# Last two groups of a four-layer transformer stack: expert sums on VectorE, the last group's slices first, the end by parts

## The diff under test

For the two last groups (6 and 7) the expert sums of a tile are made by VectorE alone (`summed`): eight operations of 128x128, each straight from PSUM and each with its expert's weight as a scalar per partition, in two chains, and one addition of the two. One tile of group 7 (tile 3, whose products come first) is weighted by ScalarE in eight operations and folded by GpSimd as before. From k 11 on, group 6's slices stand 6 or 7 steps later, and within a step the later group goes first. For group 7 the mean square is made by VectorE, and GpSimd keeps only the power; two of the four tiles' RMS scaling move to VectorE; the last LayerNorm is done in two halves by VectorE, with GpSimd's power in between, and each half is stored by its own DMA. In the steps from 197 on the expert products go round seven banks instead of four.

```diff
         POST_SLICES = 18
         LAST_STEPS = POST_AT[-1] + POST_SLICES
+        def post_at(g, k):
+
+            return POST_AT[g] + k + ((7 if k < 13 else 6) if g == NG - 2 and k > 10 else 0)
+
         def post_slices(step):
-            return [(g, step - POST_AT[g]) for g in range(NG) if 0 <= step - POST_AT[g] < POST_SLICES]
+            return [(g, k) for g in reversed(range(NG)) for k in range(POST_SLICES) if post_at(g, k) == step]
+
+        def tile_of(g, k):
+
+            return (3, 0, 1, 2)[k - 9] if g == NG - 1 else k - 9
+
+
+        SUMMED_AT_ONCE = NG - 2
+
+        def is_shared(g, j):
+            return g == NG - 1 and j == 3
...
             def next_1(step):
                 ring_1[0] += 1
+                if step >= POST_AT[NG - 1]:
+                    return (3, 4, 5, 6, 0, 1, 2)[ring_1[0] % 7]
                 return 3 + ring_1[0] % 4
...
                     banks.lend(i, s["xo_h"], g + 1)
                 if k == 6:
                     pe.wait_ge(s["hn0"], 24 + g + 1)
+                    if g == NG - 1:
+                        pe.wait_ge(s["hd_h"], 1)
                     turned(room(i), lambda j: quarter(unit(6 + g % 2), j), s["th_h"])
                     banks.lend(i, s["hb_h"], g + 1)
...
                     banks.lend(i, s["lc_h"], g + 1)
                 if 9 <= k < 13:
                     pe.wait_ge(s["w_we"], 16)
+                    j = tile_of(g, k)
                     for half in range(2):
                         i = next_1(step)
-                        pe.matmul(room(i), quarter(cf(HB, g), k - 9),
+                        pe.matmul(room(i), quarter(cf(HB, g), j),
                                   wE[:, 4 * half:4 * half + 4, :].rearrange("p e c -> p (e c)"),
                                   start=True, stop=True).then_inc(s["mo_h"], 1)
-                        banks.lend(i, s["mx_h"], 8 * g + 2 * (k - 9) + half + 1)
-                        bank_of["post", g, k, half] = i
+                        if is_shared(g, j):
+                            banks.lend(i, s["ma_h"], half + 1)
+                        else:
+                            banks.lend(i, s["mx_h"], 8 * g + 2 * j + half + 1)
+                        bank_of["post", g, j, half] = i
+                        turn_of["experts", g, j, half] = 8 * g + 2 * (k - 9) + half + 1
             guard_1(0)
...
                 dve.tensor_tensor(o, four(p3[:, :, 0:8]), four(rc).to_broadcast([128, 4, 4, 8]),
                                   ALU.mult).then_inc(s["at2"], 1)
+            def summed(g, j, comb):
+
+                xa, other = xa_tile(4 * g + j), SHARE[g % 2][:, 128 * j:128 * j + 128]
+                own.wait()
+                for n in range(4):
+                    for half in range(2):
+                        e = 4 * half + n
+                        p = quarter(bank(bank_of["post", g, j, half]), n)
+                        if n == 0:
+                            dve.wait_ge(s["mo_h"], turn_of["experts", g, j, half])
+                        else:
+                            own.wait(0 if n == 3 and half else 1)
+                        if n == 0 and half:
+                            ins = dve.tensor_scalar(other, p, comb[:, j, e:e + 1], None, ALU.mult)
+                        else:
+                            ins = dve.scalar_tensor_tensor((xa, other)[half], p, comb[:, j, e:e + 1],
+                                                           (xa, other)[half], ALU.mult, ALU.add)
+                        if n == 3:
+                            ins.then_inc(s["mx_h"], 1)
+                        else:
+                            own.done(ins)
+                dve.wait_ge(s["mx_h"], 8 * g + 2 * j + 2)
+                own.done(dve.tensor_tensor(xa, xa, other, ALU.add))
+
+            def squares_last():
+
+                s4 = slice(4 * (NG - 1), 4 * NG)
+                R, m = rs[0], mv[0]
+                dve.wait_ge(s["st0"], 24 + NG)
+                then(R[:, s4, 3], m[:, s4, 0], m[:, s4, 0], ALU.mult)
+                dve.scalar_tensor_tensor(R[:, s4, 5], R[:, s4, 3], 1e-6, m[:, s4, 1], ALU.add, ALU.add).then_inc(s["rd_h"], 1)
+
+            def last_norm(first):
+
+                g = NG - 1
+                s2 = slice(4 * g + first, 4 * g + first + 2)
+                R, m = rs[1], mv[1]
+                if first:
+                    dve.wait_ge(s["xs_h"], 4 * SUMMED_AT_ONCE + 1)
+                own.wait()
+                for i in (4 * g + first, 4 * g + first + 1):
+                    own.done(dve.bn_stats(st[:, i, :], xa_tile(i)))
+                for i in (4 * g + first, 4 * g + first + 1):
+                    own.wait(1)
+                    own.done(dve.bn_aggr(m[:, i, :], st[:, i, :]))
+                own.wait()
+                dve.tensor_scalar(R[:, s2, 5], m[:, s2, 1], 1e-5, None, ALU.add).then_inc(s["rd_h"], 1)
+                for i in (4 * g + first, 4 * g + first + 1):
+                    own.done(dve.tensor_scalar(xa_tile(i), xa_tile(i), m[:, i, 0:1], None, ALU.subtract))
+
+            def last_sum(first):
+                g = NG - 1
+                own.wait()
+                dve.wait_ge(s["rs1"], 16 + g + first // 2 + 1)
+                for i in (4 * g + first, 4 * g + first + 1):
+                    ins = dve.scalar_tensor_tensor(X[:, i, :], xa_tile(i), rs[1][:, i, 0:1], X[:, i, :], ALU.mult, ALU.add)
+                    if i % 2:
+                        ins.then_inc(s["xl_h"], 1)
+
             def post_h(g, k):
                 if k == 1:
...
                 if k == 2:
                     dve.wait_ge(s["xo_h"], g + 1)
                     stats(g, xa_tile, "h")
+                    if g == NG - 1:
+                        squares_last()
+                if k == 5 and g == NG - 1:
+                    dve.wait_ge(s["rs0"], 24 + g + 1)
+                    dve.wait_ge(s["th_h"], g - 1)
+                    for j in range(2):
+                        ins = dve.tensor_scalar(quarter(unit(6 + g % 2), j), xa_tile(4 * g + j),
+                                                rs[0][:, 4 * g + j, 0:1], None, ALU.mult)
+                    ins.then_inc(s["hd_h"], 1)
                 LG, comb, top, s0, s1, s2, s3 = [part_h(g, 32 * q, 8) for q in range(7)]
                 c0, c1, c2, c3, left, need = [part_h(g, 224 + 4 * q, 1) for q in range(6)]
...
                     own.wait()
                     own.done(dve.reciprocal(c3, c2))
                     then(s1, s0, comb, ALU.mult)
-                    then(comb, s1, c3.to_broadcast([128, 4, 8]), ALU.mult)
-                if 9 <= k < 13:
+                    if g < NG - 1:
+                        then(comb, s1, c3.to_broadcast([128, 4, 8]), ALU.mult)
+                    else:
+                        dve.tensor_tensor(comb, s1, c3.to_broadcast([128, 4, 8]), ALU.mult).then_inc(s["mc_h"], 1)
+                        dve.wait_ge(s["mc_h"], 1)
+                if 9 <= k < 13 and g >= SUMMED_AT_ONCE:
+                    if not is_shared(g, tile_of(g, k)):
+                        summed(g, tile_of(g, k), comb)
+                elif 9 <= k < 13:
                     j = k - 9
                     z = SHARE[j % 2].rearrange("p (a e c) -> p a e c", a=2, e=4)
                     if 4 * g + j >= 2:
                         dve.wait_ge(s["xs_h"], 4 * g + j - 1)
                     for half in range(2):
                         dve.wait_ge(s["mo_h"], 8 * g + 2 * j + half + 1)
-                        p = bank(bank_of["post", g, k, half]).rearrange("p (e c) -> p e c", e=4)
+                        p = bank(bank_of["post", g, j, half]).rearrange("p (e c) -> p e c", e=4)
                         dve.tensor_tensor(z[:, half, :, :], p,
                                           comb[:, j, 4 * half:4 * half + 4].unsqueeze(2).to_broadcast([128, 4, 128]),
                                           ALU.mult).then_inc(s["mx_h"], 1)
-                if k == 14:
-                    dve.wait_ge(s["xs_h"], 4 * g + 4)
+                if k == 14 and g < NG - 1:
+                    if g < SUMMED_AT_ONCE:
+                        dve.wait_ge(s["xs_h"], 4 * g + 4)
+                    else:
+                        own.wait()
                     stats(g, xa_tile, "i")
+                if k == 14 and g == NG - 1:
+                    for first in (0, 2):
+                        last_norm(first)
+                    for first in (0, 2):
+                        last_sum(first)
             guard(0)
...
                     act.wait_ge(s["rs0"], 24 + g + 1)
                     if g >= 2:
                         act.wait_ge(s["th_h"], g - 1)
-                    for j in range(4):
+                    for j in range(0 if g < NG - 1 else 2, 4):
                         ins = act.activation(quarter(unit(6 + g % 2), j), XA[:, 4 * g + j, :], ACT.Copy,
                                              scale=rs[0][:, 4 * g + j, 0:1])
...
                     act.wait_ge(s["lx_h"], g + 1)
                     act.activation(comb, s3, ACT.Exp)
```

(50 more changed lines are left out.)

## The computation

```python
def _rmsnorm(x, w):
    return x * lax.rsqrt(mean(x * x, axis=-1) + 1e-6) * w
def _moe(x, gate_w, expert_w):                  # t: 4096 tokens x 128
    logits = t @ gate_w.T                       # 8 experts
    w, sel = top_k(logits, 2)
    w = softmax(w, axis=1)
    comb = sum(w[..., None] * one_hot(sel, 8), axis=1)
    out = 0
    for e in range(8):
        out = out + comb[:, e, None] * (t @ expert_w[e].T)
    return out
h = x + _gqa(_rmsnorm(x, attn_norm_w), ...)     # 16 heads, 4 key heads, causal
out = h + _moe(_rmsnorm(h, ffn_norm_w), gate_w, expert_w)
# outside: x = x + layernorm(out)
```

## The kernel as it stood

| what | before |
|---|---|
| time, median of 3 | 1532.05 us |
| the profiled execution: own time / span | 1533.05 / 1531.8 us |
| PE busy | 1180.6 us (77%) |
| DVE busy | 1129.4 us (74%) |
| ACT busy | 734.3 us (48%) |
| POOL busy | 702.8 us (46%) |

### Its profile

One profiled execution on the slowest core, in us unless ns is written; L12 is line 12 of the kernel. 1 busy time (PEld: TensorE's weight loads), 2 busy tenths in 40 slices (PEclk: granted clock), 3 DMA queues, 4 the chain that ended last, 5 costly groups with the idle time before them and its releaser, 6 DMA issues.

```text
span 1531.8 us, 18685 instructions
## 1 busy us (share of the span) xinstructions
PE 1180.6 (77%) x5568; PEld 543.9 (36%) x5568; DVE 1129.4 (74%) x3003; ACT 734.3 (48%) x1599; POOL 702.8 (46%) x857
## 2 busy tenths in 40 slices
PE   3414897999998875667667777998989898988863
PEld 1212454555444443233222322333333333333222
DVE  5888645758988898678978785787878788876022
ACT  4634683255344343132310456656565556565741
POOL 7434673457777777437640131142413341334244
PEclk9756998999999988767865788999999999999985
DMA  3000104321111100012231302020011102000010
GB/s 108 0 0 1 47 1 113 86 71 59 42 48 35 35 15 0 0 24 44 47 47 34 66 1 51 11 35 18 12 25 24 28 7 30 4 1 3 1 42 14
DMA packets 33666, 47.02 MB, mean 31 GB/s; under 512 B 5007, under 2 KB 18191, under 8 KB 33263
## 3 DMA queue, kind: packets, MB, share of 16 engines
q1 hardware_dynamic: 30974, 43.84, 12.8%
q10 hardware_dynamic: 2592, 2.00, 0.5%
HBM read 39.14 MB, written 6.68 MB: 30 GB/s over the span
## 4 chain that ended last, share of the span: by engine, by line
PE 31%; DVE 22%; ACT 6%; issue 4%; POOL 3%; DMA 0%; ACTq 0%; DVEq 0%; POOLq 0%
PE PS L671 8%; PE PS L604 5%; PE PS L654 5%; DVE PS L1165 4%; DVE SS L1168 4%; DVE RB L1100 3%; PE PS L716 3%; PE PS L319 2%; ACT RB L1591 2%; PE PS L510 2%; DVE st L755 2%; ACT RB L1598 1%; DVE PS L1080 1%; DVE B L1100 1%; PE PS L529 1%
## 5 line engine op out<-in xcount | busy, mean ns | idle before, releaser
L1591 ACT ACTIVATE RB<-PS 128x512 f32<-128x512 f32 (+3 forms) x768 | 328.2, 497 | 221.8 <-PE PS L654 218.2
L604 PE MATMUL PS<-B 96*128 96x512 bf16 (+3 forms) x768 | 254.7, 354 | 71.2 <-DVE B L1234 23.7
L1840 POOL TENSOR_SCALAR_AFFINE_SELECT RB<-RB 128x512 f32<-128x512 f32 x128 | 81.2, 635 | 410.4 <-ACT RB L1591 410.4
L1165 DVE CUSTOM_DVE_ANT_0 PS<-PS,w_msk 128x128 f32<-128x128 f32 (+3 forms) x512 | 243.3, 503 | 29.6 <-PE PS L604 29.2
L654 PE MATMUL PS<-B 96*128 96x512 bf16 (+3 forms) x768 | 241.9, 337 | 18.4 <-ACT RB L1591 16.8
L1168 DVE TENSOR_REDUCE SS<-PS 128x1 f32<-128x512 f32 x256 | 175.1, 684 | 44.3 <-PE PS L604 43.5
L671 PE MATMUL PS<-RB,B 128*32 128x512 f32 (+3 forms) x1536 | 171.7, 519 | 14.2 <-ACT RB L1598 14.2
L604 PEld LDWEIGHTS PS<-B 96*128 96x128 bf16 x768 | 77.0, 101 | 222.1 <-DVE SS L1165 68.2
L1759 POOL TENSOR_TENSOR RB<-RB,B 128x512 f32<-128x512 f32 x64 | 82.4, 1290 | 87.8 <-DVE RB L993 65.9
L654 PEld LDWEIGHTS PS<-B 96*128 96x128 bf16 x768 | 75.6, 100 | 98.2 <-ACT RB L1591 58.9
L510 PE MATMUL PS<-B,WW 128*128 128x512 f32 x128 | 78.8, 748 | 37.3 <-DVE RB L1100 27.1
(11 more groups left out here) (243 smaller groups left out, 2232.4 us busy)
## 6 DMA issues: line engine op xcount, KB each, us to landing
B<-scrW SPq DMA_DIRECT2D x128, 128.0 KB, 3.0
B<-scrQ SPq DMA_DIRECT2D x72, 128.0 KB
scrQ<-B SPq DMA_DIRECT2D x6, 384.0 KB, 4.0
B<-scrK SPq DMA_DIRECT2D x36, 64.0 KB
X<-in_x SPq DMA_DIRECT2D x8, 256.0 KB, 9.4
out_dram<-X SPq DMA_DIRECT2D x8, 256.0 KB, 3.0
B<-in_w SPq DMA_DIRECT2D x3, 576.0 KB, 4.9
B<-in_zeros SPq DMA_DIRECT2D x9, 128.0 KB
```

The lines of the kernel that those rows point to most:

```text
L604: pe.matmul(p[:, 0:w], qs[u % 3][:, h, 128 * i:128 * i + 128], keys_of(u, h)[:, 512 * c:512 * c + w], start=True, stop=True).then_inc(s["m ...
L1165: ins = dve.tensor_tensor_reduce(p, p, msk[:, 512 - w:512], 1.0, LOWEST, ALU.add, ALU.max, MX[:, u % 2, i, h, c:c + 1])
L1591: act.activation(RB[:, 4 * (step % 3) + z, 0:w], bank(bank_of["score", step, z])[:, 0:w], ACT.Exp).then_inc(s["ex2"], 1)
L1840: pool.affine_select(out=pb, in_=pb, compare_op=ALU.is_ge, fill=0.0, base=0, pattern=[[0, 4], [1, 128]], channel_multiplier=-1).then_inc(s ...
```

## Expected

The prediction took one chain of waits at the kernel's end, with no engine full, as the bound. Its terms, -8.5 - 3 + 3.3 - 5 - 2 = -15.2 us, gave 1517 us, range 1512 to 1523.

## Timing with the edit

The kernel needs nearly the same time, 0.49% less.

The changed kernel takes 1523.57 us, median of 20 executions (1516.42 to 1529.26), against 1531.20 us before, also of 20 (1524.62 to 1537.62). The ratio is 0.9951, 95% interval 0.9935 to 0.9967: 5 to 10 us faster, most likely 7.6, where 15 were forecast. The profiled execution of the changed kernel took 1527.37 us, span 1526.0 us.

What follows compares the result with a forecast made beforehand.

Steps and rivals of the forecast that it cites:

- Everything the change touches lies behind the attention or in its last steps.: Whole kernel: the change acts only there, where one chain of waits sets the end and no engine is full.
- Group 7 first, and two tiles' products out of the last attention steps: -8.5 and -3.: Ahead of ScalarE's copy of group 7's turned heads: 8.5 us of waiting removed, and heads 3 us sooner.
- VectorE's work for group 6 delays group 7's scaling by 3.3.: Copy's end to first weighting: 5.7 us of VectorE work at 0.22 us an operation, some 2.4 hidden: plus 3.3.
- Group 7's sums take 9 us instead of 13.8.: Group 7's weighting and folding: three VectorE tiles of 2.2 us after some 2 us waiting for TensorE, minus 5.
- LayerNorm and store: -2.: Statistics to store at the end: 6.3 us becomes about 4.3 with fewer links and halves; the store stays about 2.4.
- Sum.: All terms for the kernel's end: -8.5 - 3 + 3.3 - 5 - 2 = -15.2 us, so 1517 us.
- The strongest way to the other side: VectorE's sums: scalar_tensor_tensor from PSUM at several cycles per element, 40 operations 0.73 us longer, 1546 us; chance of slower 0.03.

## Afterwards

### Why the prediction was wrong, though its sum for the end held

The forecast was 1517 us, a gain of 15, within 1512 to 1523; measured were 1523.6 us. The main cause of the outcome: the change makes the end of the kernel 14 to 16 us shorter, and its reversed order of groups takes back about 6 us at places 170 to 490 us before the end. With that order kept to the last two groups the kernel took 1516.1 us against 1532.5, ratio 0.9895; as it was made, 1523.6 against 1531.2, ratio 0.9951. The kernel before, with nothing but the reversed order at the three early places, became slower, ratio 1.0036 (0.36% or 5.5 us, interval 1.4 to 9.7). The profiles put the loss at 5.7 us. With that figure for the early reversal, the shortening of the end and the gain in time agree within 2 us in all six comparisons with the kernel before in which the order, the sums or both were altered.

- **"Everything the change touches lies behind the attention or in its last steps."** This step failed, and with it the sum lacked a term. The diff reverses the groups in every step that two of them share, and so also where groups 0/1, 2/3 and 4/5 meet. There ScalarE, which works strictly in the order of its program, had filled its wait for TensorE's turned heads with the LayerNorm of the older group. Reversed, it waits 0.38 us for them, and the LayerNorm (1.6 us) comes between the copy and the next exponentials. TensorE's idle gap grows from 0.89 to 1.52 us each time. At full clock this makes such a place 0.5 us longer, 1.5 us in all. More of TensorE's work also runs at half speed: between matmuls 2980 and 5420, counted from the start, a stretch that holds all three places, the four profiles with the old order had 14.2 us at half speed on average, the four with the reversed order 22.8. The whole stretch was 5.7 us longer, nearly all of it at the meetings of groups 2/3 and 4/5. The term of the sum that should have stood there was about plus 6; the sum had none.
- **Group 7 first, and two tiles' products out of the last attention steps: -8.5 and -3.** Held. ScalarE's copy of group 7's turned heads began 25.4 us behind a common mark (the first operation of group 6's top 2) before, and 13.6 after: 11.8 us sooner, 8.5 of them from the wait ahead of the copy and 3.3 from heads that came earlier.
- **VectorE's work for group 6 delays group 7's scaling by 3.3.** The mechanism held; from the copy's end to the first weighting it took 18.4 us instead of 14.4, so plus 3.9. An operation of the sums was issued every 0.26 us, not every 0.22, so a tile took 2.5 us instead of 2.2.
- **Group 7's sums take 9 us instead of 13.8.** This term was too large. They took 10.6 us (from the first weighting to the statistics of the last LayerNorm), a gain of 3.2 instead of 5, for two reasons: the same 0.26 us, and TensorE, whose granted clock was 0.50 from 1503 to 1512 us, gave VectorE the second half of its first tile only 3.0 us behind ScalarE's start, where 2 were assumed.
- **LayerNorm and store: -2.** This term was too small. From those statistics to the end it took 5.8 us instead of 8.7, so 2.9 less.
- **Sum.** -15.2 forecast behind the mark; -14.0, -15.4 and -15.9 in the three profiles that have the whole new end. That it came so near is in part luck, since terms up to 1.8 us off partly cancelled. The profile with the new sums and the end by parts but the old order had -10.4, the one with the new order alone -5.9.
- **The strongest way to the other side**, 0.95 us for each of VectorE's operations from PSUM, did not occur: they took 0.34 to 0.35 us each and were issued every 0.26.

The profile pair misled in a second way. The marks were 8.2 us apart, of which the stretch with the three meeting places explains 3.3; 4.8 came ahead of matmul 2980, where the kernel before, with five unused semaphores more, was itself 7.1 us later than in its first profile. Those two have the same instructions, so it is scatter from one execution to another. The Trainium skill, "TensorE: Matmul & The Clock Gate", section "Part 1: The HAM clock gate", says that one kernel shows a different number of slow matmuls from run to run, as the clock gate keeps a time base of its own. The traces agree: in the same 2440 matmuls the kernel before had 22.8 us at half speed, and with the five unused semaphores 6.8.

The same page of the Trainium skill, section "A second HAM failure mode: psum-queue depth-cycling", tells of a kernel in which frequent short idles between groups of matmuls made the granted clock swing between its two levels. These traces agree in part: at the meetings of groups 2/3 and 4/5, gaps of 1.5 us in an engine otherwise 88% busy (379.9 of 430.1 us before) went with 6.8 to 10.2 us at half speed, and gaps of 0.9 us with 0 to 6.8; at the meeting of groups 0/1 the longer gap brought no more of it. Shown are the loss of time, by putting the early reversal in and by taking it out, and the places where it arises. That the longer gap is what lowers the clock is an association over eight profiles: no run altered the gaps by other means than the order, and why the first place was spared is open.

### What to carry to other kernels

When a diff changes a rule that orders work (a sort, a `reversed`, a shared helper), list every step at which the rule now gives another order, and price each on the engines that work strictly in order, not only the place the change is named for. Keep on such an engine, between a producer and its consumer, work whose inputs are long there. And where two profiles differ ahead of the first instruction that differs, cut both at a common instruction and take a second profile of either before the difference is explained.

### What the runs showed of the hardware that was not expected

Eight `scalar_tensor_tensor` or `tensor_scalar` operations of 128x128 from PSUM, in two chains with a semaphore wait on the last but one, were issued every 0.26 us though one takes 0.34 us. So the next one starts before the last has ended; that it takes two chains for this is not shown, as no run tried one. GpSimd's power over two columns took 0.70 to 0.73 us, over four 1.01 to 1.05 us. And 0.6 us more idle at each of three places of TensorE went with 5.7 us more over a stretch of 430 us, of which only 1.5 stand there at full clock.
